# Row maxima of causal attention: six piece products of 96 rows become four of 64 rows, two heads at a time in two row halves of the array

### What is the reference?

```python
scores = jnp.einsum('bhqk,bhsk->bhqs', q, k) / jnp.sqrt(jnp.float32(dk))   # dk = 16
scores = jnp.where(causal_mask, jnp.float32(-1000000000.0), scores)
weights = jax.nn.softmax(scores, axis=-1)
ctx = jnp.einsum('bhqs,bhsk->bhqk', weights, v)
```

### What was edited?

Row maxima now come from four of the six piece products (64 rows). Heads 0 and 1 have their pieces in rows 0 to 63, heads 2 and 3 in rows 64 to 127; a row unit issues a product from each half in turn, into two of the three banks, and then two masks. There are 6 row units a slot in place of 11, at the even steps, with 12 bank fills in place of 11. Key products contract 98 rows (heads 0, 1) or 128 rows (heads 2, 3, with 32 rows of which 30 are zeros), in place of 98. The loads of the pieces into rows are 13 in place of 12, from a store in which two heads lie side by side; GpSimd clears rows and writes ones at the start of the first attention, and clears rows at the start of the second.

```diff
+LOWER, UPPER = 0, 1
+HEADS_OF = (slice(0, 2), slice(2, 4))
+HEAD_ROWS = {LOWER: slice(0, 98), UPPER: slice(0, 128)}
+MAX_SCORE_ROWS = {LOWER: slice(0, 64), UPPER: slice(64, 128)}
+SHIFT_ROWS = {LOWER: slice(96, 98), UPPER: slice(32, 34)}
+ZERO_ROWS = slice(32, 64)
-ROW_UNITS = [(0, (0, 1, 2, 3)), (1, (0, 1)), (1, (2, 3))] + [(2, (h,)) for h in range(HG)] + [(3, (h,)) for h in range(HG)]
+ROW_UNITS = [(0, ((0, 1), (2, 3))), (1, ((0, 1), (2, 3))), (2, ((0,), (2,))), (2, ((1,), (3,))), (3, ((0,), (2,))), (3, ((1,), (3,)))]
+ROW_AT = {0: 0, 2: 1, 4: 2, 6: 3, 8: 4, 10: 5}
+ROW_FILLS = 2 * len(ROW_UNITS)
...
                 def store_parts(c, j, parity):
-                    sp.dma_start(part_dram[parity, j].rearrange("s p t -> p s t"), parts[j][:]).then_inc(parts_out[parity][j // 2], 16)
+                    for part in range(3):
+                        sp.dma_start(part_dram[parity, j, part].rearrange("d h t -> h d t"), parts[j][:, part, :]).then_inc(parts_out[parity][j // 2], 16)
...
                 def rows_unit(c, g, u):
-                    wait(pe, row_max, row_before(u, c * NG + g))
-                    for k, h in enumerate(heads):
-                        pe.matmul(out[:, k * n:(k + 1) * n], q_rows[g][0:SROWS, h, qt * P:(qt + 1) * P],
-                                  k_rows[g][0:SROWS, h, 0:n], start=(k == 0), stop=False, skip_group_check=True)
-                    diag = out[:, 0:len(heads) * n].rearrange("p (h n) -> p h n", n=n)[:, :, qt * P:n]
-                    pe.matmul(diag, ident_bf[:], neg_mask[:, 0:len(heads), :], start=False, stop=True,
-                              skip_group_check=True).then_inc(row_scores, 1)
+                    fill = (c * NG + g) * ROW_FILLS + 2 * u
+                    outs = [row_ps[(fill + half) % ROW_BANKS] for half in (LOWER, UPPER)]
...
+                    wait(pe, row_max, fill + 2 - ROW_BANKS)
+                    for k in range(len(pair[LOWER])):
+                        for half in (LOWER, UPPER):
+                            rows, h = MAX_SCORE_ROWS[half], pair[half][k]
+                            pe.matmul(outs[half][:, k * n:(k + 1) * n], q_rows[g][rows, h, qt * P:(qt + 1) * P],
+                                      k_rows[g][rows, h, 0:n], start=(k == 0), stop=False, skip_group_check=True)
+                    for half in (LOWER, UPPER):
+                        heads = len(pair[half])
+                        diag = outs[half][:, 0:heads * n].rearrange("p (h n) -> p h n", n=n)[:, :, qt * P:n]
+                        pe.matmul(diag, ident_bf[:], neg_mask[:, 0:heads, :], start=False, stop=True,
+                                  skip_group_check=True).then_inc(row_scores, 1)
...
             def _(pool):
+                for rows in q_rows + (k_rows if first else []):
+                    ins = pool.memset(rows[ZERO_ROWS, HEADS_OF[UPPER], :], 0.0)
+                ins.then_inc(ones_done, 1)
+                pool.wait_ge(ones_done, 1)
                 if first:
-                    for n, rows in enumerate(k_rows):
-                        pool.memset(rows[SROWS:MROWS, :, :].bitcast(F32), PAIR_OF_ONES).then_inc(ones_done, 1)
-                        pool.wait_ge(ones_done, n + 1)
+                    for half in (LOWER, UPPER):
+                        for rows in k_rows:
+                            ins = pool.memset(rows[SHIFT_ROWS[half], HEADS_OF[half], :], 1.0)
+                        ins.then_inc(ones_done, 1)
+                        pool.wait_ge(ones_done, 2 + half)
```

More of the change, by code:

```diff
@@ L41 @@
 MASKED = -1e30
-PAIR_OF_ONES = 1.0019378662109375
 E_N = 8
@@ L141 @@
 KROWS = (0, 1, 2, 0, 1, 0)
-SROWS = len(QROWS) * DK
-MROWS = SROWS + 2
-ROW_UNITS = [(0, (0, 1, 2, 3)), (1, (0, 1)), (1, (2, 3))] + [(2, (h,)) for h in range(HG)] + [(3, (h,)) for h in range(HG)]
+NPROD = len(QROWS)
+LOWER, UPPER = 0, 1
[4 more added lines that the diff above has]
+ZERO_ROWS = slice(32, 64)
+PIECE_ROWS = {
+    "q": ((LOWER, 0, 3, 0, 0), (LOWER, 48, 2, 1, 0), (LOWER, 80, 1, 2, 0), (UPPER, 64, 3, 0, 0), (UPPER, 112, 1, 1, 0), (UPPER, 0, 2, 1, 1)),
+    "k": ((LOWER, 0, 3, 0, 1), (LOWER, 48, 2, 0, 1), (LOWER, 80, 1, 0, 0), (UPPER, 64, 3, 0, 1), (UPPER, 112, 1, 0, 0), (UPPER, 0, 1, 1, 0), (UPPER, 16, 1, 0, 0)),
+}
+ROWS_IN = 16 * sum(len(v) for v in PIECE_ROWS.values())
+ROW_UNITS = [(0, ((0, 1), (2, 3))), (1, ((0, 1), (2, 3))), (2, ((0,), (2,))), (2, ((1,), (3,))), (3, ((0,), (2,))), (3, ((1,), (3,)))]
+ROW_AT = {0: 0, 2: 1, 4: 2, 6: 3, 8: 4, 10: 5}
+ROW_FILLS = 2 * len(ROW_UNITS)
 KEY_UNITS = [(0, (h,)) for h in range(HG)] + [(1, (h,)) for h in range(HG)] + [(2, (0, 1)), (2, (2, 3)), (3, (0, 1, 2, 3))]
-NU = len(ROW_UNITS)
-assert NU == len(KEY_UNITS)
+NU = len(KEY_UNITS)
 KEY_DONE = [max(u for u, (kt, _) in enumerate(KEY_UNITS) if kt == t) + 1 for t in range(TT)]
@@ L153 @@
 VCOLS = 32
-def row_before(u, g4):
-    return g4 * NU + (u - ROW_BANKS + 1 if u >= ROW_BANKS else {0: 9, 1: 10, 2: 8}[u] + 1 - NU)
 ATT_HOOKS = {
@@ L248, in attention_phase @@
     ident, ident_bf, neg_mask, minus_half, eps = (consts[n] for n in ("ident", "ident_bf", "neg_mask", "minus_half", "eps"))
-    part_dram = nc.dram_tensor(f"{name}_parts", (2, 4, 3, P, SEQ), BF16).ap()
+    part_dram = nc.dram_tensor(f"{name}_parts", (2, 4, 3, DK, P // DK, SEQ), BF16).ap()
     max_dram = nc.dram_tensor(f"{name}_max", (NG, 2, HG * TT, P), BF16).ap()
@@ L278, in attention_phase @@
         parts = [early(f"parts_{n}", [P, 3, SEQ], BF16) for n in PARTS]
-        q_rows = [early(f"q_rows{g}", [MROWS, HG, SEQ], BF16) for g in range(NG)]
+        q_rows = [early(f"q_rows{g}", [P, HG, SEQ], BF16) for g in range(NG)]
         probs = [early(f"probs{i}", [P, PT_OFF[TT]]) for i in range(2)]
@@ L316, in attention_phase @@
         MEMSETS = 2 if first else 1
+        ONES_ALL = 3 if first else 1
         passed = consts["passed"]
@@ L425, in store_parts @@
                     sp.wait_ge(low_done, c * 4 + (j + 1))
-                    sp.dma_start(part_dram[parity, j].rearrange("s p t -> p s t"), parts[j][:]).then_inc(parts_out[parity][j // 2], 16)
+                    for part in range(3):
+                        sp.dma_start(part_dram[parity, j, part].rearrange("d h t -> h d t"), parts[j][:, part, :]).then_inc(parts_out[parity][j // 2], 16)
                 def load_rows(c, g, parity):
-                    wait_apart(sp, parts_out[parity][g // 2], (c - parity) * 16 + 32, passed["sp"])
+                    wait_apart(sp, parts_out[parity][g // 2], (c - parity) * 48 + 96, passed["sp"])
                     wait(sp, key_scores, ((c - 1) * NG + (g + 1)) * NU)
-                    for rows, order, j0 in ((q_rows, QROWS, 0), (k_rows, KROWS, 1)):
+                    for rows, which, j0 in ((q_rows, "q", 0), (k_rows, "k", 1)):
                         src = part_dram[parity, j0 + g // 2 * 2]
[L434 to L437, removed]
+                        for half, row, n, part, step in PIECE_ROWS[which]:
+                            at = g % 2 * HG + HEADS_OF[half].start
+                            pieces = src[part:part + (n if step else 1), :, at:at + 2, :].rearrange("s d h t -> s d (h t)")
+                            if not step:
+                                pieces = pieces.to_broadcast([n, DK, 2 * SEQ])
+                            sp.dma_start(rows[g][row:row + n * DK, HEADS_OF[half], :].rearrange("r h t -> r (h t)"), pieces).then_inc(rows_in[g], 16)
                 def body(c, kind, parity):
@@ L462, in body @@
                                     sp.wait_ge(max_out[mg % 2], (b * 2 + (mg // 2 + 1)) * 16)
-                                    sp.dma_start(q_rows[mg][SROWS:MROWS, :, :].rearrange("s h t -> s (h t)"),
-                                                 max_dram[mg].rearrange("s r t -> s (r t)")).then_inc(max_in[mg], 16)
+                                    for half in (LOWER, UPPER):
+                                        sp.dma_start(q_rows[mg][SHIFT_ROWS[half], HEADS_OF[half], :].rearrange("s h t -> s (h t)"),
+                                                     max_dram[mg][:, half * 2 * TT:(half + 1) * 2 * TT, :].rearrange("s r p -> s (r p)")).then_inc(max_in[mg], 16)
                             for job, b, bank, turn in late_hooks(c, kind, g, step, LAG_STORE, flush=False):
@@ L484, in _ @@
                 for mg in range(NG):
-                    sp.wait_ge(max_in[mg], 16 * NSEQ)
+                    sp.wait_ge(max_in[mg], 32 * NSEQ)
             @block.tensor
@@ L489, in rows_unit @@
                 def rows_unit(c, g, u):
-                    qt, heads = ROW_UNITS[u]
+                    qt, pair = ROW_UNITS[u]
                     n = (qt + 1) * P
-                    out = row_ps[u % ROW_BANKS]
+                    fill = (c * NG + g) * ROW_FILLS + 2 * u
+                    outs = [row_ps[(fill + half) % ROW_BANKS] for half in (LOWER, UPPER)]
                     if u == 0:
-                        pe.wait_ge(rows_in[g], (c + 1) * (16 * 2 * len(QROWS)))
```

(41 more changed lines are left out.)

### What does the profiler show before the change?

The page is one execution under the profiler, slowest core; times in us unless marked ns, Lnnn a source line. Parts: engine busy times, 40 slices in busy tenths (PEclk is TensorE's granted clock), DMA queues, the critical chain, the costliest instruction groups (busy, mean ns, idle before and its releaser), DMA issues. The chain is left out here.

```text
span 1613.6 us, 30463 instructions
## 1 busy us (share of the span) xinstructions
PE 1443.5 (89%) x9786; PEld 1005.9 (62%) x9787; DVE 926.1 (57%) x2169; ACT 794.3 (49%) x1625; POOL 667.0 (41%) x708
## 2 busy tenths in 40 slices
PE   3799999999959999779999999999728999999994
PEld 2455665556438888655655555565316888888883
DVE  3677667776627777557787777777332333333331
ACT  1266556665625555416566566556403444444441
POOL 4244444454212333345466665764321322333231
PEclk9899999999979999879999999999858999999997
DMA  7533333233122543533333443444582333333334
GB/s 136 154 92 95 98 101 102 80 96 100 42 76 92 167 162 116 174 100 118 98 116 119 130 127 107 130 133 163 202 294 44 50 52 50 53 50 52 50 53 121
DMA packets 175510, 173.32 MB, mean 107 GB/s; under 512 B 47777, under 2 KB 159777, under 8 KB 174241
## 3 DMA queue, kind: packets, MB, share of 16 engines
q1 hardware_dynamic: 151168, 133.09, 27.7%
q0 software_dynamic: 13296, 18.00, 6.8%
q10 hardware_dynamic: 10928, 20.73, 3.8%
HBM read 105.73 MB, written 70.20 MB: 109 GB/s over the span
## 5 line engine op out<-in xcount | busy, mean ns | idle before, releaser
L985 DVE TENSOR_REDUCE self_maxes<-self_row 128x1 f32<-128x384 f32 (+3 forms) x352 | 213.9, 637 | 97.1 <-PE self_row L501 95.7
L985 DVE TENSOR_REDUCE ffn_maxes<-ffn_row 128x1 f32<-128x384 f32 (+3 forms) x352 | 216.1, 635 | 88.0 <-PE ffn_row L501 86.9
L673 ACT ACTIVATE self_probs<-self_key 128x512 f32<-128x512 f32 (+1 forms) x352 | 185.6, 558 | 96.4 <-PE self_key L513 92.9
L673 ACT ACTIVATE ffn_probs<-ffn_key 128x512 f32<-128x512 f32 (+1 forms) x352 | 186.1, 558 | 94.2 <-PE ffn_key L513 90.8
L1675 POOL DMA_INDIRECT result_rows<-y_sb,expert_meta x71 | 114.9, 1618 | 278.2 <-DVE y_sb L1767 248.6
L1102 POOL TENSOR_SCALAR_AFFINE_SELECT self_probs<-self_probs 128x512 f32<-128x512 f32 x128 | 80.5, 635 | 162.2 <-ACT self_probs L673 162.1
L498 PE MATMUL self_row<-k_rows,self_q_rows 96*128 96x384 bf16 (+3 forms) x512 | 130.8, 308 | 17.1 <-DMA k_rows<-self_parts 12.9
L498 PE MATMUL ffn_row<-k_rows,ffn_q_rows 96*128 96x384 bf16 (+3 forms) x512 | 131.2, 308 | 15.7 <-DVE ffn_maxes L985 9.2
L1733 ACT ACTIVATE y_sb<-expert_ht 128x512 f32<-128x512 f32 x71 | 42.4, 597 | 203.1 <-PE expert_ht L1696 203.1
L1722 PE MATMUL expert_out<-x_sb,y_sb 128*128 x568 | 134.4, 379 | 0.8 <-ACT y_sb L1733 0.8
L513 PE MATMUL ffn_key<-ffn_q_rows,k_rows 98*128 98x256 bf16 (+3 forms) x512 | 127.6, 302 | 6.2 <-DMA ffn_q_rows<-ffn_max 4.6
(11 more groups left out here) (319 smaller groups left out, 3352.0 us busy)
## 6 DMA issues: line engine op xcount, KB each, us to landing
split_weights<-y_sb SPq DMA_DIRECT2D x64, 256.0 KB, 2.6
hidden_w<-split_weights ACTq DMA_DIRECT2D x8, 2048.0 KB
self_q_rows<-self_parts SPq DMA_DIRECT2D x192, 64.0 KB, 2.3
k_rows<-self_parts SPq DMA_DIRECT2D x192, 64.0 KB, 2.2
ffn_q_rows<-ffn_parts SPq DMA_DIRECT2D x192, 64.0 KB, 2.3
k_rows<-ffn_parts SPq DMA_DIRECT2D x192, 64.0 KB, 2.3
y_sb<-sorted_rows SPq DMA_DIRECT2D x71, 128.0 KB, 2.1
y_sb<-in_L_ffn_w_dram SPq DMA_DIRECT2D x32, 256.0 KB, 3.3
```

Source lines behind the costliest of these rows:

```text
L673: act.activation(probs[g % 2][:, at:at + len(heads) * n], key_ps[(u + g) % 2][:, 0:len(heads) * n], ACT.Exp, scale=DK ** -0.5).then_inc(ex ...
L985: dve.tensor_reduce(maxes[g % 2][:, heads[0]:heads[-1] + 1, qt], row_ps[step % ROW_BANKS][:, 0:len(heads) * n].rearrange("p (h n) -> p h n ...
```

### What were the times without the change?

| | |
|---|---|
| time, median of 3 | 1610.51 us |
| profiled execution: its own time, its span | 1615.29 us, 1613.6 us |
| span 100 to 540 us (first causal attention): TensorE, VectorE, ScalarE, GpSimd busy | 417.64, 296.15, 253.46, 173.72 us of 440 |
| span 700 to 1130 us (second causal attention): the same four | 403.76, 326.06, 250.50, 256.18 us of 430 |
| granted TensorE clock in both stretches | 0.98 |
| row scores `L498`, both attentions | 130.8 + 131.2 us busy |

### Did it help?

Slower: a run takes 3.6% more time than it did.

The changed kernel took 1672.74 us (four executions, 1669.35 to 1673.82) against 1611.11 us for the kernel before: a ratio of 1.0365, 95% interval 1.034 to 1.039, slower by about 59 us. The forecast was 1617 us, range 1590 to 1643.

A forecast was written before the change was run, and what follows sets the result against it. TensorE was taken to bound both attentions; -70 us for side-by-side products, +75 for shape changes, +7 for memsets and +3 for banks made about +15 us, which was halved, giving 1617 us, range 1590 to 1643.

The forecast's parts named there:

- a row unit needing two of three banks: Row units of both attentions: needing two of three banks at once leaves VectorE less room, counted as 3 us.
- TensorE bounds the attentions: Both causal attentions: TensorE busy 417.64 of 440 us and 403.76 of 430 us, well ahead of VectorE.
- The cancelling of saving and shape changes: Row products of both attentions: 70 us saved side by side against 75 us added by changes of array shape.
- products side by side: Row products: two halves running together save 1.1 us a slot, 70 us over 64 slots.
- entering (0.09 us): Row units on TensorE: about three new entries a slot into their array shape, about 0.09 us each.
- leaving (0.15 us): Row units on TensorE: six leavings of their array shape a slot, 0.15 us each, read from the values' product.
- that condition of the forecast: Row products: the 70 us saving holds if the two halves run side by side, as the values' product's column tiles do.
- GpSimd's memsets: Opening memsets grow from four to sixteen: 5 us of delay counted, and 2 us for four in the second attention.
- the transfers: DMA changes of the new layout: claimed to stay off the path, with no time counted.
- The first normalisation: Start of the kernel: stands behind the opening memsets at 9.64 us; sixteen memsets would end near 19 us.
- halved for doubt: The sum of about +15 us was halved, as the switching figure may contain work of the values' product itself.

### Why was the prediction wrong?

**The main cause was named and priced at a sixteenth.** The forecast said that a row unit needing two of three banks leaves VectorE less room, and counted 3 us, without a working. That is the term that failed. The kernel before with nothing but the pairs (six row units at every second step, each filling two banks) took 1659.5 us, a ratio of 1.0298, so this term is 48 us of the 59; TensorE's waits on row maxima rose from 13 to 50 us in it. Within a slot a pair may start only when at most one filled bank is still unreduced, where before it could be two. At the border between two slots the kernel before allowed no more than one either; there it is the order that changed. Before, the first unit of a slot waited for the last fill but one, issued a step earlier; now it waits for the first of two fills issued in the step just ahead of it. More than half of the waits (25.6 of 48.3 us in the changed kernel) stand at this border, where two 512-column reductions take 1.29 us and the first of them must be done. Taking one of the three banks away from the kernel before, and nothing else, gave 1669.1 us with 56.5 us of such waits, so less room alone can cost as much; how the 48 us divide between room and order is open. VectorE was busy only 67% and 76% of the two stretches, and that said little: it is an average, and the wait is set where the schedule is narrowest.

**TensorE's clock, in no term of the forecast, carries part of the loss.** In the two attentions it stood at the lower of its two levels for 26.3 us before, 58.4 us with the pairs alone and 66.6 us in the changed kernel. By the times of a pair at either level (0.54 and 0.32 us) this costs the changed kernel about 12 us, an estimate. No run separates it from the waits: with pairs alone and reductions cut to 128 keys the waits on maxima fell to 20.3 us, and the lower clock still held for 46.0 us, against 23.6 us in the kernel before with the same cut.

**That TensorE bounds the attentions was right of the kernel before, and incomplete.** TensorE was busy 95% and 94% of the two stretches with three banks and single fills; pairs, or one bank less, were enough to make it wait for VectorE. With VectorE's reductions cut to 128 keys the kernel before gained 0.8%, so VectorE mattered a little even then.

**The cancelling of saving and shape changes held, with both terms too large.** The forecast had 70 us saved by products side by side and 75 us lost by entering (0.09 us) and leaving (0.15 us) their array shape. Measured: with full-shape products in the otherwise changed kernel it took 1679.5 us, with the halves 1672.7, ratios 1.0393 and 1.0365 with overlapping intervals. In TensorE's own time, from one start to the next, the halves took 35 us off the row products and added about 22 us elsewhere. The halves do run side by side (0.32 us for two products of 512 columns against 0.22 for one), so that condition of the forecast was met. Entering costs 0.09 us, and only after work of full shape, as forecast; after the values' product, itself in tiles, nothing is added (1.00 us, as before). Leaving is nearer to 0.10 than to the 0.15 us read from that product. The Trainium skill, page TensorEngine Tiling (Array Packing), Key Properties, states that a change of tiling mode drains TensorE; the trace agrees, with 0.32 us from a projection of full shape to the row products where 0.23 is usual.

**The start-up was put at half its size, and on another engine.** The forecast put 7 us on GpSimd's memsets and held the transfers to be off the path. The new layout as a whole cost 15 us. The first normalisation, read as standing behind the memsets, had in fact waited 3.00 us for VectorE before, so part of their growth was free; they moved the first projection by only 1.1 us. The wait for loaded rows grew by 5.0 us in the first attention and 6.5 us in the second, behind three stores for one and 13 loads for 12. That the transfers make most of the 15 us is read from these waits; no run took them back alone.

**The sum.** +5 for shapes, +7 for memsets, +3 for banks made 15 us, halved for doubt; measured in that order it is -5 (within the noise), +15 (with the transfers) and +48.

The Trainium skill, page TensorEngine Tiling (Array Packing), Gotcha 1: PSUM Pressure, says that row tiles write to different PSUM banks and so press on PSUM. This case agrees, and shows the price where banks are short: 48.3 us of waits on the reductions in the changed kernel against 13.0 before.

### What carries over to other kernels?

Running two products side by side takes two result banks at once; count how many filled banks may then wait for their reader when the next unit starts, and check it at the narrowest place of the schedule; here that was where one slot of the pipeline meets the next. Where banks can't be had, try the new order alone, with the old products, before building the rest: here that one edit showed most of the loss. A shape of the array that is left again after every pair gave back here most of what it saved; count the entries and leavings, and place such units where entering is free, as it was here behind the values' product.

### What did the runs show of the hardware?

- Busy time of overlapping products tells little: the row products' busy time fell by 119.5 us, the time until the next start by 31 us.
- The price of entering the row halves depends on what came before: 0.09 us after a projection of full shape, nothing after a product in four column tiles (1.00 us from its start to the row products, as before).
- Less room for TensorE came with a lower clock: between the first and the last row product of the two attentions it stood at 1.2 GHz for 26.3 us in the kernel before, 58.4 with pairs alone and 57.4 with one bank less. In all three it first fell while TensorE waited for the loaded rows ahead of each attention.
- When VectorE's reductions were cut, waits for transfers that had been hidden came out: in the changed kernel the waits for loaded rows rose from 31.2 to 38.5 us and those of the key products for the shifts from 10.3 to 18.3 us.
